# Attention and experts: part of a rounding split moves to GpSimd, small routing operands move to PSUM, and GpSimd waits for the normalized rows before it splits weights

### What is the reference?

```python
query = einsum('bqi,ih->bqh', layernorm(x), Wq) + bq          # 1024 x 128
key, value = ctx @ Wk + bk, ctx @ Wv + bv                     # 6404 x 128
x = x + tanh(g_xattn) * (softmax(query @ key.T / sqrt(128)) @ value)
n = layernorm(x)
route_w = softmax(n @ Wr + br)                                # 1024 x 8
routed = route_w * top2_mask; routed /= routed.sum(-1)
h = relu(n @ W1[e] + b1[e])                                   # 8 x 1024 x 512
x = x + tanh(g_ffn) * sum_e(routed[:, e] * (h @ W2[e] + b2[e]))
```

### What does the change do?

1. In the last units of the first block (15 to 25, eleven of them) ScalarE writes the unrounded exponentials to a part of `shared` in SBUF in place of PSUM, and GpSimd makes `ex_lo` from them; VectorE leaves these out. The scores of the next unit but one then wait for ScalarE alone, and the values for GpSimd.
2. For the second block's routing, one operand or the result of most small VectorE operations lies in PSUM bank 4 (logits, comparison, ranks, inverse sum, tile counts, places, slots). The first block's `chosen` and `both` are made beside the second block; beside the third only the second block's.
3. GpSimd waits for the normalized rows of the second block (`norm_ready`) ahead of its first weight split; before, this wait stood behind the splits.

```diff
...
-                  rank=18, weights=20, pick=21, share=23)
-POST_PLACED = dict(u_copy=2, project=3, gate=3, residual=3, stats=4, scale=5, turn=6, logits=7, shift=7, compare=8, exp=8,
+                  rank=18, choose=19, weights=20, pick=21, share=23)
+POST_PLACED = dict(limits=1, u_copy=2, project=3, gate=3, residual=3, stats=4, scale=5, turn=6, logits=7, shift=7, compare=8, exp=8,
...
+POOL_LO_FROM = 15
...
+        POOL_LO = range(POOL_LO_FROM, UNITS)
+
+        def wait_lo(engine, u):
+            if u in POOL_LO:
+                engine.wait_ge(pool_lo_ready, u - POOL_LO.start + 1)
+            else:
+                engine.wait_ge(lo_ready, u + 1 - (len(POOL_LO) if u >= UNITS else 0))
+
+        def ex_whole(u, js, n):
+            return shared[:, E * P + (u % P_RING) * 2 * P * BLOCK_TILES[0]:][:, 0:len(js) * n].rearrange("p (k n) -> p k n", n=n)
...
+        NB1 = BLOCK_TILES[PLACED_LAST]
+        CHOICE = ps[:, 4, :]
+        bounds = list(itertools.accumulate([NB1 * E, NB1 * E * E, NB1 * E, NB1, PLACED, E, PLACED * E, TOP * PLACED, E], initial=0))
+        lg_p = CHOICE[:, bounds[0]:bounds[1]].rearrange("p (t e) -> p t e", e=E)
+        cmp_p = CHOICE[:, bounds[1]:bounds[2]].rearrange("p (t e f) -> p t e f", e=E, f=E)
+        rank_p = CHOICE[:, bounds[2]:bounds[3]].rearrange("p (t e) -> p t e", e=E)
+        einv_p = CHOICE[:, bounds[3]:bounds[4]]
+        full_p = CHOICE[:, bounds[4]:bounds[5]]
+        tiles_of = CHOICE[:, bounds[5]:bounds[6]]
+        place = CHOICE[:, bounds[6]:bounds[7]].rearrange("p (t e) -> p t e", e=E)
+        slot_f = CHOICE[:, bounds[7]:bounds[8]].rearrange("p (k t) -> p k t", t=PLACED)
+        end_of = CHOICE[:, bounds[8]:bounds[9]]
+        assert bounds[9] <= BANK
...
+            for u in POOL_LO:
+                js = unit_chunks(u)
+                n = width(0)
+                pool.wait_ge(ex_ready, u + 1)
+                pool.wait_ge(ex_used, u - P_RING + 1)
+                nc.gpsimd.tensor_tensor(ex_pair(ex_lo, u % P_RING, js, n), ex_whole(u, js, n),
+                                        ex_pair(ex_hi, u % P_RING, js, n).bitcast(F32), ALU.subtract).then_inc(pool_lo_ready, 1)
...
+            pool.wait_ge(norm_ready, 2 * NB - 2)
             for e in range(PLACE_BEHIND):
                 split_weights(e)
             pool.wait_ge(slots_ready, 1)
             pool.wait_ge(zeroes_in, 16)
-            pool.wait_ge(norm_ready, 2 * NB - 2)
...
-                        act.wait_ge(lo_ready, u - P_RING + 1)
+                        wait_lo(act, u - P_RING)
                     scores = SPAIR[u % 2][:, 0:len(js), 0:n]
                     nc.scalar.activation(ex_pair(ex_hi, u % P_RING, js, n), scores, ACT.Exp)
-                    nc.scalar.activation(scores, scores, ACT.Exp).then_inc(ex_ready, 1)
+                    if u == POOL_LO.start:
+                        act.wait_ge(ctxT_lo_ready, NW)
+                    whole = ex_whole(u, js, n) if u in POOL_LO else scores
+                    nc.scalar.activation(whole, scores, ACT.Exp).then_inc(ex_ready, 1)
...
-                                                 br_sb[:, :].unsqueeze(1).to_broadcast([P, nt, E]), ALU.add))
-                    step(nc.vector.tensor_reduce(lmax[:, ts], lg[:, ts, :], AX.X, ALU.max))
-                    nc.vector.tensor_tensor(ld[:, ts, :], lg[:, ts, :],
+                    logits = bank[:, 0:nt * E].rearrange("p (t e) -> p t e", e=E)
+                    bias = br_sb[:, :].unsqueeze(1).to_broadcast([P, nt, E])
+                    from_ = lg[:, ts, :]
+                    if b == PLACED_LAST:
+                        from_ = lg_p
+                        nc.vector.tensor_tensor(lg_p, logits, bias, ALU.add)
+                    step(nc.vector.tensor_tensor(lg[:, ts, :], logits, bias, ALU.add))
+                    step(nc.vector.tensor_reduce(lmax[:, ts], from_, AX.X, ALU.max))
+                    nc.vector.tensor_tensor(ld[:, ts, :], from_,
                                             lmax[:, ts].unsqueeze(2).to_broadcast([P, nt, E]),
                                             ALU.subtract).then_inc(soft_in, 1)
                 if step_at(b, i, "compare"):
 
                     own = lg[:, ts, :].unsqueeze(3).to_broadcast([P, nt, E, E])
-                    other = lg[:, ts, :].unsqueeze(2).to_broadcast([P, nt, E, E])
+                    other = (lg_p if b == PLACED_LAST else lg[:, ts, :]).unsqueeze(2).to_broadcast([P, nt, E, E])
                     nc.vector.tensor_tensor(cmp_gt[:, 0:nt, :, :], other, own, ALU.is_gt)
-                    step(nc.vector.tensor_tensor(cmp_eq[:, 0:nt, :, :], other, own, ALU.is_equal))
+                    equal = cmp_p if b == PLACED_LAST else cmp_eq[:, 0:nt, :, :]
+                    step(nc.vector.tensor_tensor(equal, other, own, ALU.is_equal))
                 if step_at(b, i, "rank"):
                     dve.wait_ge(earlier_ready, 1)
-                    step(nc.vector.tensor_tensor(cmp_eq[:, 0:nt, :, :], cmp_eq[:, 0:nt, :, :],
+                    equal = cmp_p if b == PLACED_LAST else cmp_eq[:, 0:nt, :, :]
+                    step(nc.vector.tensor_tensor(equal, equal,
                                                  earlier[:, :, :].unsqueeze(1).to_broadcast([P, nt, E, E]),
                                                  ALU.mult))
-                    step(nc.vector.tensor_tensor(cmp_gt[:, 0:nt, :, :], cmp_gt[:, 0:nt, :, :],
-                                                 cmp_eq[:, 0:nt, :, :], ALU.add))
-                    step(nc.vector.tensor_reduce(rank[:, ts, :], cmp_gt[:, 0:nt, :, :], AX.X, ALU.add))
+                    step(nc.vector.tensor_tensor(equal, equal, cmp_gt[:, 0:nt, :, :], ALU.add))
+                    step(nc.vector.tensor_reduce(rank_p if b == PLACED_LAST else rank[:, ts, :], equal, AX.X, ALU.add))
...
-                    placed = rank[:, 0:PLACED, :]
-                    nc.vector.tensor_scalar(chosen[:, 0, :, :], placed, 0.0, None, ALU.is_equal)
-                    nc.vector.tensor_scalar(chosen[:, 1, :, :], placed, 1.0, None, ALU.is_equal)
-                    nc.vector.tensor_scalar(both[:, :, :], placed, float(TOP), None, ALU.is_lt).then_inc(chosen_ready, 1)
+                    placed = rank_p if b == PLACED_LAST else rank[:, ts, :]
+                    nc.vector.tensor_scalar(chosen[:, 0, ts, :], placed, 0.0, None, ALU.is_equal)
+                    nc.vector.tensor_scalar(chosen[:, 1, ts, :], placed, 1.0, None, ALU.is_equal)
+                    nc.vector.tensor_scalar(both[:, ts, :], placed, float(TOP), None, ALU.is_lt).then_inc(chosen_ready, 1)
+                if step_at(b, i, "limits"):
+                    dve.wait_ge(tables_ready, 1)
+                    step(nc.vector.tensor_copy(full_p, full[:, :]))
...
-                    step(nc.vector.tensor_reduce(tiles_of[:, :], filled[:, :, :], AX.X, ALU.add))
+                                                 full_p.unsqueeze(1).to_broadcast([P, E, PLACED]), ALU.is_gt))
+                    step(nc.vector.tensor_reduce(tiles_of, filled[:, :, :], AX.X, ALU.add))
                 if step_at(b, i, "slots"):
 
                     step(nc.vector.tensor_tensor(tiles_before[:, :, :], earlier[:, :, :],
-                                                 tiles_of[:, :].unsqueeze(1).to_broadcast([P, E, E]), ALU.mult))
+                                                 tiles_of.unsqueeze(1).to_broadcast([P, E, E]), ALU.mult))
...
-                    dve.wait_ge(ex_ready, u + 1)
-                    if u >= P_RING:
-                        dve.wait_ge(ex_used, u - P_RING + 1)
-                    whole = SPAIR[u % 2][:, 0:len(js), 0:n]
-                    nc.vector.tensor_tensor(ex_pair(ex_lo, u % P_RING, js, n), whole,
-                                            ex_pair(ex_hi, u % P_RING, js, n).bitcast(F32),
-                                            ALU.subtract).then_inc(lo_ready, 1)
+                    if u not in POOL_LO:
+                        dve.wait_ge(ex_ready, u + 1)
+                        if u >= P_RING:
+                            dve.wait_ge(ex_used, u - P_RING + 1)
+                        whole = SPAIR[u % 2][:, 0:len(js), 0:n]
+                        nc.vector.tensor_tensor(ex_pair(ex_lo, u % P_RING, js, n), whole,
+                                                ex_pair(ex_hi, u % P_RING, js, n).bitcast(F32),
+                                                ALU.subtract).then_inc(lo_ready, 1)
...
-                    pe.wait_ge(lo_ready, u - 1)
+                    if u - 2 in POOL_LO:
+                        pe.wait_ge(ex_ready, u - 1)
+                    else:
+                        wait_lo(pe, u - 2)
...
-                pe.wait_ge(lo_ready, u + 1)
+                wait_lo(pe, u)
...
-                    pe.wait_ge(chosen_ready, 1)
+                    pe.wait_ge(chosen_ready, PLACED_LAST + 1)
...
```

More of the change, by code:

```diff
@@ L20 @@
+import itertools
 from contextlib import ExitStack
@@ L97, in attention_experts @@
     PLACED = FIRST_TILE[-1]
+    PLACED_LAST = NB - 2
```

(49 more changed lines are left out.)

### What did one profiled run look like?

One profiled execution on the slowest core, in us unless ns is written; L12 is line 12 of the kernel. 1 busy time (PEld: TensorE's weight loads), 2 busy tenths in 40 slices (PEclk: granted clock), 3 DMA queues, 4 the chain that ended last, 5 costly groups with the idle time before them and its releaser, 6 DMA issues.

```text
span 298.9 us, 5078 instructions
## 1 busy us (share of the span) xinstructions
PE 278.1 (93%) x1667; PEld 254.4 (85%) x1667; DVE 221.1 (74%) x421; ACT 187.8 (63%) x339; POOL 99.0 (33%) x136
## 2 busy tenths in 40 slices
PE   7998999999999999999968979989998999994995
PEld 7666899999999999998868979978987988993994
DVE  4895889998788878895482597756796796553696
ACT  2981765556565665665773557968455656955892
POOL 3795999200000300000032143750025434474220
PEclk9997999999999999999995889999999999997799
DMA  6500010592000000000002040263101013141112
GB/s 209 217 2 0 1 64 11 152 342 81 0 2 0 0 3 0 0 3 0 2 0 70 0 141 12 105 182 109 45 9 37 27 38 79 30 103 29 55 36 88
DMA packets 18485, 17.08 MB, mean 57 GB/s; under 512 B 2410, under 2 KB 14940, under 8 KB 18460
## 3 DMA queue, kind: packets, MB, share of 16 engines
q1 hardware_dynamic: 17372, 15.31, 17.0%
q0 software_dynamic: 640, 1.31, 1.6%
q10 hardware_dynamic: 448, 0.14, 0.2%
HBM read 13.34 MB, written 3.42 MB: 56 GB/s over the span
## 4 chain that ended last, share of the span: by engine, by line
PE 78%; DVE 12%; issue 3%; DMA 3%; ACT 2%; POOL 1%; SPq 1%; DVEq 0%; ACTq 0%; another core or an unknown queue 0%; POOLq 0%
PE ps L1303 8%; PE ps L1305 8%; PE ps L1281 8%; PE ps L1304 8%; PE ps L1282 7%; PE ps L1283 7%; PE ps L1217 6%; DVE pmax L872 5%; PE ps L1391 3%; PE ps L1418 2%; PE ps L1454 2%; PE ps L1416 2%; PE ps L1455 2%; PE ps L1417 2%; PE ps L1456 2%
## 5 line engine op out<-in xcount | busy, mean ns | idle before, releaser
L782 ACT ACTIVATE ex_hi<-ps 128x768 fp32r<-128x768 f32 (+1 forms) x78 | 57.0, 731 | 68.6 <-PE ps L1283 65.1
L1052 DVE TENSOR_TENSOR ex_lo<-ps,ex_hi 128x768 fp32r<-128x768 f32 (+1 forms) x78 | 66.4, 852 | 33.2 <-ACT ps L783 30.7
L872 DVE TENSOR_REDUCE pmax<-ps 128x1 f32<-128x512 f32 (+2 forms) x92 | 63.8, 732 | 7.3 <-PE ps L1217 6.1
L783 ACT ACTIVATE ps<-ps 128x768 f32<-128x768 f32 (+1 forms) x78 | 56.5, 724 | 0.0
L1281 PE MATMUL ps<-q_hi,ctxT_hi 97*128 97x384 f32 (+1 forms) x153 | 51.0, 333 | 1.4 <-DVE ex_lo L1052 1.3
L1303 PE MATMUL ps<-ex_hi,ctx_both 128*97 128x384 f32 (+1 forms) x153 | 51.0, 333 | 0.0
L1282 PE MATMUL ps<-q_lo,ctxT_hi 96*128 96x384 f32 (+1 forms) x153 | 50.0, 327 | 0.0
L1304 PE MATMUL ps<-ex_hi,ctx_both 128*96 128x384 f32 (+1 forms) x153 | 49.7, 325 | 0.0
L1305 PE MATMUL ps<-ex_lo,ctx_both 128*97 128x384 f32 (+1 forms) x153 | 49.7, 325 | 0.0
L1283 PE MATMUL ps<-q_hi,ctxT_lo 96*128 96x384 f32 (+1 forms) x153 | 49.6, 324 | 0.0
L520 POOL TENSOR_TENSOR rstd<-veps,minus_half 128x3 f32<-128x3 f32 (+1 forms) x6 | 5.0, 831 | 111.0 <-DVE veps L859 111.0
(11 more groups left out here) (195 smaller groups left out, 524.1 us busy)
## 6 DMA issues: line engine op xcount, KB each, us to landing
raw<-in_ctx_dram SPq DMA_DIRECT2D x6, 384.0 KB, 6.4
w_raw<-in_L_ffn_W_dram SPq DMA_DIRECT2D x8, 256.0 KB, 4.0
raw<-in_L_ffn_W_dram SPq DMA_DIRECT2D x8, 256.0 KB, 5.6
raw<-in_L_ffn_b_dram SPq DMA_DIRECT2D x8, 256.0 KB
shared<-routing SPq DMA_DIRECT2D x8, 192.0 KB
x_slots<-shared SPq DMA_DIRECT2D x1, 1088.0 KB, 6.3
y_slots<-shared SPq DMA_DIRECT2D x17, 64.0 KB, 1.5
shared<-in_L_ffn_b_dram SPq DMA_DIRECT2D x1, 512.0 KB, 3.5
```

The lines of the kernel that those rows point to most:

```text
L782: nc.scalar.activation(ex_pair(ex_hi, u % P_RING, js, n), scores, ACT.Exp)
L783: nc.scalar.activation(scores, scores, ACT.Exp).then_inc(ex_ready, 1)
L872: nc.vector.tensor_reduce(pmax[:, FIRST_TILE[b] + t, place:place + 1], max_home(s)[:, 0:w], AX.X, ALU.max).then_inc(max_reduced, 1)
L1052: nc.vector.tensor_tensor(ex_pair(ex_lo, u % P_RING, js, n), whole, ex_pair(ex_hi, u % P_RING, js, n).bitcast(F32), ALU.subtract).then_inc ...
```

### How fast was the old version?

| what | before |
|---|---|
| time, median of 3 runs (lowest to highest) | 300.05 us (299.61 to 300.55) |
| the profiled execution: its time, its span | 300.68 us, 298.9 us |
| mean granted clock of TensorE | 0.96 |
| TensorE matmuls busy | 278.1 us (93%), 1667 |
| VectorE busy | 221.1 us (74%), 421 instructions |
| ScalarE busy | 187.8 us (63%), 339 instructions |
| GpSimd busy | 99.0 us (33%), 136 instructions |

### Did it help?

The kernel now needs 2.6% less time.

| what | before | after |
|---|---|---|
| time, median of 10 runs each (lowest to highest) | 298.72 us (295.52 to 300.57) | 290.25 us (289.13 to 291.26) |
| ratio after to before, 95% interval | | 0.9744 (0.9701 to 0.9787) |
| the profiled execution: time, span | 300.68, 298.9 us | 289.88, 287.8 us |
| mean granted clock | 0.960 | 0.979 |

With more runs than the three that the prediction had, the median of before is 298.72 us. The kernel is 8.5 us faster. The profiled execution of before is a long one, 2.0 us above its median, so the differences between the two profiles are larger than those between the medians. The ratios in this document leave out executions more than 1.5% above the fastest of their kernel, here three of the ten of before, so this one is a little nearer to 1 than that of the two medians, 0.972.

What follows compares the result with a forecast made beforehand. The prediction took TensorE to bound the first block and saw the gain beside the third, where TensorE waits. Its sum: 300.05 - 0.2 - 1.7 - 4.0 - 1.3 + 0.6 = 293.4, say 293.5 us, range 290.5 to 297.5.

Steps and rivals of the forecast that it cites:

- The clock: Behind TensorE's idle time beside the third block: about 6 us of full-speed work lost to the lower clock, 4 us regained.
- The normalizations: Beside the third block, GpSimd held back until VectorE's three normalizations end: 1.05 us in place of 2.76, 1.7 us less.
- The choice: Later tensor_scalar beside a GpSimd split, TensorE waiting 1.51 us: with PSUM operand or result no waiting for GpSimd, 1.3 us less.
- GpSimd's `ex_lo` in the first block: First block, split moved from VectorE to idle GpSimd: VectorE gets slack, TensorE's work stays, 0 to 0.3 us gained.
- ScalarE's roundings: With TensorE at full speed, it will at times wait for roundings on ScalarE, 19.87 us busy of 32: 0.6 us more.
- The other side: Slowed VectorE operations weren't waiting for GpSimd, clock falls as before, extra copies add about 1 us: 301 us; chance of slower 0.04.

### Why was the prediction right, and which terms were mis-sized?

The forecast was 293.5 us (290.5 to 297.5), 6.5 us less than the 300.05 us known then. Measured were 290.25 us, 8.5 us less than the 298.72 us of before by its ten runs, a ratio of 0.974. As a ratio the forecast was 0.978 (0.968 to 0.992). The direction and the mechanism held; the gain was under-sized by 2 us. The median lies 0.25 us below the range in microseconds, but the kernel before had itself come out 1.3 us lower with more runs, and as a ratio the result is well inside.

**The main cause.** Beside the third block two chains on VectorE, which TensorE waits for, had been held up by GpSimd's weight splits, and each wait was followed by a stretch at half clock. The change removes both causes: GpSimd no longer starts a split ahead of the normalizations, and the operations of the router's choice have an operand or result in PSUM. With the moved wait alone the kernel took 0.979 of the time before, with the PSUM operands (and the first block's choice made a block earlier) alone 0.977, and with both and nothing else 0.957 and, run again, 0.968. In the profiled executions 10.3 us of the 11.1 us lie in the second and third blocks: 4.4 us of idle time that TensorE no longer has, and 6.2 us that it had lost at half clock; these two come to 0.3 us more than was measured.

**The clock (forecast 4 us; 6.2 in the profiled executions, about 4 by the medians).** I had allowed for a short fall behind the wait that remains. That wait is 1.44 us, and there was no fall behind it in any of the five profiled executions with the moved wait, so by the profiles the term was 2.2 us too small. But the profiled execution of the kernel before took 300.68 us, 2.0 us more than its median, and that of the changed kernel 289.88 us, 0.4 less than its own. If the waits give their 4.4 us in every execution, 4.1 of the 8.5 us between the medians are left for the clock and all else (an estimate), which is what was forecast. By the medians it is the waits that were mis-sized: 4.4 us against 2.6 (0.2 + 1.7 + 1.3 - 0.6).

That the long fall comes from idleness is shown: with 28 idle transposes in the long wait of the kernel before, which leave its normalizations at 2.79 us, the clock stayed at 1.00 behind it and the kernel took 0.975 of its time (0.967 to 0.983). The Trainium skill, "TensorE: Matmul & The Clock Gate", Part 1, says that the gate's default is the lower rate and that activity releases it; the trace agrees (0.50 behind the idle stretch, 1.00 with it filled). The length of the fall varied: the same wait of 3.3 us was followed by about 9 us at 0.50 in the kernel before and by less than 4 us in the one with the PSUM operands alone.

**The normalizations (forecast 1.7 us; measured 1.9).** I took 1.05 us for the three, they took 0.86. The cause is shown by the moved wait alone: 0.86 us with GpSimd idle, 2.76 with its splits ahead. Of these 2.76 us two normalizations took 1.28 and 1.30 us, as long as one split (1.27), and the third, behind the two splits, 0.33.

**The choice (forecast 1.3 us; measured 1.5, and 1.0 more further on).** With the later waits counted the term was 1.2 us too small. A comparison started 0.19 us after a GpSimd split takes 1.32 us with both inputs in SBUF and 0.35 us with one in PSUM. The Trainium skill, "SBUF — State Buffer", section "Who interferes with whom", gives a rule: a VectorE instruction with two SBUF inputs contends with a GpSimd instruction that reads SBUF, one with at most one SBUF input and outside the two-port modes doesn't. Both halves agree with the two comparisons. Its remark on the two-port modes, that whoever issues first keeps the shared ports for the whole instruction, fits the two normalizations that took as long as a split; that they ran in such a mode isn't shown. These and the operation that makes `chosen` (1.10 us for 40 columns beside a split) are tensor_scalars with one SBUF tile as input and an SBUF result, and they waited too, so a single SBUF input wasn't enough to keep clear of GpSimd. In the changed kernel no split runs beside `chosen`, so what PSUM does for it isn't shown. What I hadn't counted are waits late in the third block, which fell from 2.0 to 1.0 us. The longest ends with VectorE's `ex_lo` behind late exponentials of ScalarE; it was 1.32 to 2.18 us in the three profiled kernels without the PSUM operands and 0.54 to 0.60 us in the five with them. Why is not shown. It matters more than its size: with the moved wait alone it was 1.93 us, with the idle transposes 2.18, and the clock fell behind it in both.

**GpSimd's `ex_lo` in the first block (forecast 0 to 0.3 us; measured 0).** TensorE bounds that block. From the third unit to the second block it takes 44.92 us with the part and 44.93 without. VectorE's busy time there fell from 9.42 to 5.61 us of 10, which buys nothing.

**ScalarE's roundings (forecast 0.6 us against; not seen).** ScalarE is busy for 27.17 us of the 32 from 158 us on, and TensorE fills all 32.

**The other side (301 us, if the slow operations hadn't waited for GpSimd).** It fell: without a split beside them the normalizations took 0.86 us in place of 2.76.

Open: whether GpSimd's `ex_lo` costs 0.5% somewhere (the medians with and without it are 290.27 and 288.67 us, with overlapping ranges), how the gain with the PSUM operands and the earlier choice divides between the two, what holds ScalarE up late in the third block, and why the same wait is followed by falls of different length.

### What carries over to other kernels?

Look at what follows a wait on TensorE, not only at the wait: in the profiled executions here 4.4 us of saved idle time came with 6.2 us less lost to the clock. Where a VectorE chain that TensorE waits for runs beside GpSimd work with slack, hold GpSimd back until the chain is done, or put an operand of each two-input VectorE operation in PSUM (0.35 us in place of 1.32 here). That a VectorE operation has only one SBUF input doesn't free it: the normalizations, with an SBUF result, waited. Moving work from an engine that doesn't bound the stage was worth nothing here, however busy it looked (VectorE at 9.4 us of 10).

### What did the runs show of the hardware that I had not expected?

- A wait of 1.5 us on TensorE was followed by a fall to half clock, for about 3 us, in the kernel before and in the one with the moved wait, and by none in the one with the filled wait; a wait of 1.44 us, some 13 us earlier in the kernel, was followed by none in five executions. In the kernel before, the wait of 1.5 us ended at 175.4 us and the clock fell at about 177 us, when TensorE was busy again.
- The kernel's time goes with its mean granted clock: in single executions of the kernel before on the second chip, 295.78 us at 0.983, 299.62 us at 0.966 and 303.39 us at 0.952. On the same chip an execution of the changed kernel at 0.985 took 289.47 us, some 6 us less than 295.78 at nearly the same clock, so the clock is not the whole gain.
